# A ring of seven buffers, W loaded behind x, and a new order in the opening of a recurrent block with a coupling network

## What was changed

The ring has seven buffers instead of five: the two of `sv_`, which took W, join it. W is loaded behind the last tile of x, into four buffers of the ring as their last sums are done, and is scaled in two parts: two quarters between the global net's input and its result, two behind cycle 1 of tile 0. The weights of the global net's first layer go to `pre`. On TensorE the sums z stand between the first layers of tile 0, in another order; the eight attention groups of tile 0, which stood ahead of the tiles' loop, stand in the loop's first iteration. VectorE takes the inverse of a group behind the statistics of the next one; ScalarE's roots are placed to match. The weights of layer 2 and 3 are asked for after the third inverse, not the second, those of the global net after the fifth. The allocation of PSUM banks follows the new order.

```diff
@@ buffers
-        gw1b = sv_[1][:].bitcast(BF16)...
-        ring = [xr[0], xr[1], Zb, vs_flat, xn[2]]
+        gw1b = pre[:]...bitcast(BF16)...
+        ring = [xr[0], xr[1], Zb, vs_flat, xn[2], sv_[0], sv_[1]]
+        w_stage = [(Zb, 9), (vs_flat, 10), (sv_[0], 12), (sv_[1], 13)]
@@ SyncE
             def ring_load(i):
-                if i >= 5:
-                    sync.wait_ge(s_z, i - 4)
-                sync.dma_start(out=ring[i % 5][:, :], in_=xr_h[i]).then_inc(s_rl[i % 5], 16)
+                if i >= 7:
+                    sync.wait_ge(s_z, i - 6)
+                sync.dma_start(out=ring[i % 7][:, :], in_=xr_h[i]).then_inc(s_rl[i % 7], 16)
...
             def w_load(i):
-                if i >= 2:
-                    sync.wait_ge(s_wc, i - 1)
-                sync.dma_start(out=sv_[i % 2][:], in_=wts_h[i]).then_inc(s_wst[i % 2], 16)
+                buf, tile = w_stage[i]
+                sync.wait_ge(s_z, tile + 1)
+                sync.dma_start(out=buf[:, :], in_=wts_h[i]).then_inc(s_wst[i], 16)
...
             x_load(1)
-            ring_load(3)
-            ring_load(4)
-            w_load(0)
-            w_load(1)
-            for i in range(5, 10):
+            for i in range(3, NT):
                 ring_load(i)
-            w_load(2)
-            ring_load(10)
-            ring_load(11)
-            w_load(3)
-            for i in range(12, NT):
-                ring_load(i)
+            for i in range(4):
+                w_load(i)
@@ GpSimd
-            pool.wait_ge(s_r, 2)
+            pool.wait_ge(s_r, 3)
             pool.dma_start(out=w2b[:], in_=w2_h).then_inc(s_w2, 16)
             pool.dma_start(out=w3b[:], in_=w3_h).then_inc(s_w3, 16)
             halo(0)
-            pool.wait_ge(s_r, 4)
+            pool.wait_ge(s_r, 5)
             pool.dma_start(out=gw2b[:], in_=g2_h).then_inc(s_g2, 16)
-            pool.wait_ge(s_wc, 4)
             pool.dma_start(out=gw1b, in_=g1_h).then_inc(s_g1, 16)
@@ ScalarE
             cast_x(0)
-            root(2)
             for j in range(3):
                 snap(0, j)
+            root(2)
             gelu_u(0, 0)
...
             snap(0, 3)
-            root(3)
             for j in (2, 3):
                 gelu_u(0, j)
                 keep_u(0, j)
-            root(4)
             cast_x(1)
             cast_scan(0)
+            for g in range(3, 6):
+                root(g)
             gelu2(0, 0, 0)
             gelu2(0, 0, 1)
+            root(6)
             gelu3(0, 0)
+            root(7)
             tanh_k(0, 0)
-            for g in range(5, 8):
-                root(g)
-            evict(0, 0)
-            evict(0, 1)
             root(8)
-            evict(0, 2)
             root(9)
...
-            evict(0, 3)
...
                 tanh_k(k, 1)
+                if k == 0:
+                    for d in range(4):
+                        evict(k, d)
@@ VectorE
             stats(2)
+            normalise(1)
             inverse(2)
-            normalise(1)
             scan(0)
             stats(3)
-            inverse(3)
-            scale_w(0)
-            scale_w(1)
-            stats(4)
-            inverse(4)
-            turn(0)
-            stats(5)
-            inverse(5)
-            scale_w(2)
-            stats(6)
-            inverse(6)
-            scale_w(3)
-            for g in range(7, 10):
+            for g in range(4, 10):
                 stats(g)
-                inverse(g)
-            turn(1)
+                inverse(g - 1)
+                if g == 5:
+                    turn(0)
+            inverse(9)
...
                               op0=ALU.add, op1=ALU.mult).then_inc(s_gd, 1)
+            turn(1)
+            scale_w(0)
+            scale_w(1)
             dve.wait_ge(s_ga, 3)
...
                 cycle1(k)
+                if k == 0:
+                    scale_w(2)
+                    scale_w(3)
@@ TensorE
             z_sum(1)
-            z_sum(2)
...
             u_net(0, 0)
             u_net(0, 1)
+            z_sum(2)
             z_sum(3)
...
             u_net(0, 3)
-            for i in range(4, 7):
-                z_sum(i)
+            z_sum(4)
+            z_sum(5)
             pe.wait_ge(s_w2, 16)
             layer2(0, 0)
+            z_sum(6)
+            z_sum(7)
             pe.wait_ge(s_w3, 16)
             layer3(0, 0)
+            z_sum(8)
+            z_sum(9)
             layer4(0, 0)
-            for i in range(7, 12):
+            for i in range(10, NT):
                 z_sum(i)
-            pe.wait_ge(s_wc, 4)
-            pe.wait_ge(s_diag, 1)
-            for e in range(4):
-                attention(0, e)
-            z_sum(12)
-            z_sum(13)
-            attention(0, 4)
-            attention(0, 5)
-            z_sum(14)
-            z_sum(15)
             bank, full = empty("gz")
...
-            attention(0, 6)
-            attention(0, 7)
...
-                cut = [2, 4, 5, 6] if k + 1 < NT else [2, 4, 4, 4]
-                if k >= 1:
-                    for e in range(cut[0], cut[1]):
-                        attention(k, e)
+                cut = [2, 4, 5, 6]
+                if k == 0:
+                    cut = [0, 0, 2, 4]
+                if k == NT - 1:
+                    cut = [2, 4, 4, 4]
+                for e in range(cut[0], cut[1]):
+                    attention(k, e)
                 layer2(k, 1)
-                if k >= 1:
-                    for e in range(cut[1], cut[2]):
-                        attention(k, e)
+                if k == 0:
+                    pe.wait_ge(s_wc, 4)
+                    pe.wait_ge(s_diag, 1)
+                for e in range(cut[1], cut[2]):
+                    attention(k, e)
                 layer3(k, 1)
-                if k >= 1:
-                    for e in range(cut[2], cut[3]):
-                        attention(k, e)
+                for e in range(cut[2], cut[3]):
+                    attention(k, e)
                 layer4(k, 1)
-                if k >= 1:
-                    for e in range(cut[3], NCH):
-                        attention(k, e)
+                for e in range(cut[3], NCH):
+                    attention(k, e)
```

More of the change, by code:

```diff
@@ L83, in build_nc @@
     place(("l4", 0, 0), 2)
-    place(("a", 0, 0), 4)
-    place(("a", 0, 1), 0)
-    place(("a", 0, 2), 2)
     place("gz", 4)
@@ L90, in build_nc @@
     place("g3", 4)
-    place(("a", 0, 3), 2)
     r = (0, 2, 4, 6)
@@ L97, in build_nc @@
         place(("l2", k, 1, 1), r[3])
-        if k > 0:
+        if k == 0:
+            place(("a", k, 0), r[0])
+            place(("l3", k, 1), r[2])
+            place(("a", k, 1), r[1])
+            place(("l4", k, 1), r[3])
+            place(("a", k, 2), r[2])
+            place(("a", k, 3), r[3])
+        else:
             place(("a", k, 2), r[0])
-        place(("l3", k, 1), r[2])
-        place(("l4", k, 1), r[3])
-        if k > 0:
+            place(("l3", k, 1), r[2])
+            place(("l4", k, 1), r[3])
             place(("a", k, 3), r[1])
-        r = r[2:] + r[:2]
+            r = r[2:] + r[:2]
         if k + 1 < NT:
@@ L181, in build_nc @@
         pb = [e_(nc.psum_tensor(f"pb{i}", [P, 512], F32)) for i in range(8)]
-        gw1b = sv_[1][:].bitcast(BF16).rearrange("p (c m) -> p c m", c=NCH)
+        gw1b = pre[:].rearrange("p a b t -> p (a b t)").bitcast(BF16).rearrange("p (c m) -> p c m", c=NCH)
         vs_flat = Vs[:].rearrange("p c t -> p (c t)")
-        ring = [xr[0], xr[1], Zb, vs_flat, xn[2]]
+        ring = [xr[0], xr[1], Zb, vs_flat, xn[2], sv_[0], sv_[1]]
+        w_stage = [(Zb, 9), (vs_flat, 10), (sv_[0], 12), (sv_[1], 13)]
         z_sb = scanb[:, 0, :]
@@ L207, in build_nc @@
         s_g2 = sem("s_g2")
-        s_wst = [sem(f"s_wst{i}") for i in range(2)]
-        s_rl = [sem(f"s_rl{i}") for i in range(5)]
+        s_wst = [sem(f"s_wst{i}") for i in range(4)]
+        s_rl = [sem(f"s_rl{i}") for i in range(7)]
         s_x = [sem(f"s_x{i}") for i in range(3)]
@@ L624, in stats @@
                 for i in GROUPS[g]:
-                    dve.wait_ge(s_rl[i % 5], 16 * (i // 5 + 1))
+                    dve.wait_ge(s_rl[i % 7], 16 * (i // 7 + 1))
                     for b in range(2):
@@ L628, in stats @@
                             n = dve.bn_stats(out=bnst[:, 2 * (i % 2) + b, h, :],
-                                             in_=bl(ring[i % 5])[:, b, h * 512:(h + 1) * 512])
+                                             in_=bl(ring[i % 7])[:, b, h * 512:(h + 1) * 512])
                 n.then_inc(s_bn, 1)
@@ L704, in scale_w @@
             def scale_w(i):
-                dve.wait_ge(s_wst[i % 2], 16 * (i // 2 + 1))
+                dve.wait_ge(s_wst[i], 16)
                 for b in range(2):
                     c = 2 * i + b
-                    w = dve.tensor_scalar(out=wtsb[:, c, :], in0=bl(sv_[i % 2])[:, b, :],
+                    w = dve.tensor_scalar(out=wtsb[:, c, :], in0=bl(w_stage[i][0])[:, b, :],
```

(30 more changed lines are left out.)

## The program it belongs to

```python
xn = layernorm(x)                                   # over the 1024 features
# recurrent branch
s[t] = a * s[t-1] + (1 - a) * xn[t]                 # a = sigmoid(decay_logit)
s_out = s @ W.T + b + depthwise_conv5(xn) + conv_b
# coupling branch
gf = global_net(mean over t of xn)                  # 1024 -> 512 -> 256 -> 1, gelu, gelu, sigmoid
out = xn
for _ in range(3):
    tf = coupling_net(out)                          # 1024 -> 1024 -> 512 -> 256 -> 1, gelu x3, sigmoid
    coupling = 0.1 + range * (0.7 * gf + 0.3 * tf - 0.5) * 2
    out = out + coupling * twist(out)               # twist permutes and negates quarters of the features
y = x + s_out * silu(out)
```

## The kernel as it stood

| what | value |
|---|---|
| median of 3 runs | 746.95 us (746.76 to 747.53) |
| the profiled execution | 747.2 us |
| its span on the slowest core | 745.6 us (cores 741.3 to 745.6) |
| busy: TensorE, VectorE, ScalarE, GpSimd | 84%, 80%, 73%, 9% |
| granted TensorE clock, 40 to 60, 60 to 80, 80 to 100, 100 to 120, 120 to 140, 140 to 160 us | 0.59, 0.92, 0.84, 0.84, 0.59, 0.96 |
| DMA share in the same stretches | 1.00, 0.64, 0.90, 0.66, 0.44, 0.07 |
| busy in 60 to 120 us: TensorE, VectorE, ScalarE | 36.4, 41.7, 23.5 us |
| busy in 219 to 258 us: TensorE, VectorE, ScalarE | 38.0, 34.7, 34.1 us of 39 |

### Profiler output for the unedited kernel

One profiled execution on the slowest core, in us unless ns is written; L12 is line 12 of the kernel. 1 busy time (PEld: TensorE's weight loads), 2 busy tenths in 40 slices (PEclk: granted clock), 3 DMA queues, 4 the chain that ended last, 5 costly groups with the idle time before them and its releaser, 6 DMA issues.

```text
span 745.6 us, 16025 instructions; the slowest of 8 cores (741.3 to 745.6 us)
## 1 busy us (share of the span) xinstructions
PE 629.3 (84%) x5544; PEld 522.8 (70%) x5544; DVE 599.2 (80%) x884; ACT 541.3 (73%) x1084; POOL 69.8 (9%) x112
## 2 busy tenths in 40 slices
PE   2327565799999999999999999999999999999860
PEld 0215343578888888888888888888888888888740
DVE  1598582379898989898989898888888888887847
ACT  0016512388989898989898989797979797979561
POOL 6000000000202020202020202020202020200000
PEclk9559886799999999999999999999999999999985
DMA  8996992301555555554546454545454545440532
GB/s 143 311 271 201 289 245 81 87 16 46 84 159 82 160 85 157 82 159 86 150 86 155 88 154 88 148 94 148 95 146 96 146 94 142 91 114 9 163 58 113
DMA packets 28238, 95.48 MB, mean 128 GB/s; under 512 B 2304, under 2 KB 16640, under 8 KB 19200
## 3 DMA queue, kind: packets, MB, share of 16 engines
q0 software_dynamic: 4896, 35.13, 27.2%
q1 hardware_dynamic: 23264, 59.33, 24.7%
HBM read 67.68 MB, written 16.81 MB: 113 GB/s over the span
## 4 chain that ended last, share of the span: by engine, by line
DVE 36%; issue 26%; ACT 18%; PE 13%; DMA 5%; DVEq 1%; ACTq 0%; SPq 0%
PE pb L984 9%; ACT h L470 6%; ACT h L448 5%; DMA xr<-x_n 5%; DVE xn L801 5%; DVE bnst L628 3%; DVE pre L734 3%; DVE pre L775 3%; DVE tk L722 3%; ACT h L477 2%; ACT Us L463 2%; DVE Vs L762 2%; PE pb L998 2%; DVE pre L741 2%; DVE Zb L805 1%
## 5 line engine op out<-in xcount | busy, mean ns | idle before, releaser
L984 PE MATMUL pb<-h,w2b 128*128 128x256 bf16 x1536 | 189.1, 276 | 24.0 <-ACT h L470 14.9
L984 PEld LDWEIGHTS pb<-h,w2b 128*128 128x128 bf16 x1536 | 147.0, 99 | 59.6 <-issue 40.1
L1017 PE MATMUL pb<-svb,wtsb 128*128 128x256 bf16 x1024 | 135.7, 277 | 0.0
L1017 PEld LDWEIGHTS pb<-svb,wtsb 128*128 128x128 bf16 x1024 | 100.7, 99 | 14.5 <-issue 1.6
L470 ACT ACTIVATE h<-pre,svec_s 128x256 bf16<-128x256 f32 x256 | 109.6, 513 | 1.3 <-DVE pre L741 0.6
L477 ACT ACTIVATE h<-pb,svec_s 128x256 bf16<-128x256 f32 x192 | 82.3, 495 | 22.0 <-PE pb L984 21.2
L1022 PE MATMUL pb<-xnb,diag 128*128 128x256 bf16 x640 | 92.7, 276 | 0.0
L697 DVE TENSOR_TENSOR_SCAN scanb<-a_s,carry,xn 128x256 f32<-128x256 f32 x128 | 83.9, 728 | 0.1
L722 DVE TENSOR_SCALAR tk<-tk,c1col,c0col 128x256 f32<-128x256 f32 x48 | 19.7, 410 | 71.1 <-ACT tk L488 70.9
L1022 PEld LDWEIGHTS pb<-xnb,diag 128*128 128x128 bf16 x640 | 63.1, 99 | 8.5
L497 ACT ACTIVATE sret<-pb,bsum 128x256 f32<-128x256 f32 x128 | 51.2, 463 | 15.1 <-PE pb L1022 15.1
(11 more groups left out here) (122 smaller groups left out, 889.8 us busy)
## 6 DMA issues: line engine op xcount, KB each, us to landing
xr<-x_t POOLq DMA_DIRECT2D x15, 1024.0 KB, 9.6
y_t<-xr SPq DMA_DIRECT2D x15, 1024.0 KB, 4.1
xn<-MR SPq DMA_DIRECT2D x14, 1024.0 KB, 5.0
xn<-x_t POOLq DMA_DIRECT2D x14, 1024.0 KB, 8.9
xr<-x_n SPq DMA_DIRECT2D x7, 1024.0 KB, 21.4
sret<-w_ret_t SPq DMA_DIRECT2D x4, 1024.0 KB, 29.3
MR<-scr_stats SPq DMA_DIRECT2D x14, 256.0 KB, 7.2
xn<-x_t SPq DMA_DIRECT2D x3, 1024.0 KB, 23.4
```

The lines of the kernel that those rows point to most:

```text
L984: i = pe.matmul(out=bank[:, m * TT:(m + 1) * TT], lhsT=w2b[:, cc, e * P:(e + 1) * P], rhs=h1[c == 0][:, cc, :], start=(cc == 0), stop=(cc ...
L1017: pe.matmul(out=o, lhsT=wtsb[:, c, e * P:(e + 1) * P], rhs=svb[:, c, :], start=(c == 0), stop=False)
```

## A guess before measuring

The prediction took VectorE's chain through the sixteen tiles' statistics, z, the global net and first coupling to bound the opening. It summed -19 us before that coupling and +10 behind it to -9: 738.5 us, range 732 to 746.

## Timing with the edit

Run time went down by 0.95%.

The changed kernel takes 739.98 us (median of 4 runs, 739.4 to 741.81), the kernel before 746.86 us: a ratio of 0.9905, 95% interval 0.9893 to 0.9917, so 6.9 us less.

A forecast was written before the change was run, and what follows sets the result against it.

The forecast's parts named there:

- The shape of the sum: Whole kernel: 19 us gained ahead of cycle 1's first coupling, 10 us lost between it and tile 1's coupling.
- The first coupling comes some 18 to 19 us earlier: Opening, VectorE's chain up to cycle 1's first coupling: it would come at about 111 us instead of 130.07.
- I take back about 2 for new waits: Opening: about 2 us lost to loads of tiles 11 to 15 hanging on sums and layer 2's weights asked for later.
- The three things to leave the chain: VectorE's statistics: root wait 5.99 us, last tile's wait 5.96 us and scaling W 5.5 us all vanish, 17.5 us.
- That distance, 37.7 us: From the first coupling to tile 1's coupling: grows by about 10 us, as tile 0's attention groups move there.
- The delay of tile 1's first layer: TensorE, first coupling to tile 1's first layer: 25 to 28 us instead of 16.4, with eight attention groups ahead.
- The steady tiles keep their period: Tiles' loop after tile 1's coupling: the time per tile stays unchanged.
- The way to slower: TensorE stalls at sums between layers, gaining only 8 us, while half-clock attention costs 13: 752 us; slower had chance 0.11.

## Looking back

### Why the prediction was nearly right, with two terms off

**The main cause.** The kernel is 6.9 us faster because the first coupling of cycle 1, which every tile waits for, comes 13.95 us sooner on the core shown (116.12 instead of 130.07 us), of which 5.86 are given back behind it. Most of the 13.95 us comes with the seven buffers and W loaded behind x: with the old order of sums (TensorE's, which free a buffer), roots (ScalarE's) and inverses (VectorE's) put back, and seven buffers kept, the first coupling still comes at 118.85 us and the kernel takes 741.87 us, 0.49% less than before, so 11.2 of the 13.95 us do not need the new order. Read off the trace, two things have left VectorE's list there: the wait for the last tile, 5.96 us, whose load is now let go earlier, and the scaling of W, 5.5 us, which now stands behind the statistics. Together they come to about the 11.2 us; no run separates them. Tile 0's attention has left the opening too, which by itself, in the kernel before, brought the first coupling 1.4 us sooner, by a shorter wait for the last tile. With the new order kept and only five buffers, VectorE waits 30.3 us for tiles and the kernel takes 762.36 us, 2.1% more than before. How much the buffers and W's place in the queue each give stays open: five buffers with W behind x were tried in the new order only.

**The shape of the sum, a gain ahead of the first coupling and a loss behind it: right.** Moving tile 0's attention into the loop, alone in the kernel before, made it 0.8% slower (752.52 us). Without it the change would be worth 0.95 + 0.80%, an estimated 13 us, if the two simply add, which no run shows. The forecast of 9 us came near the 6.9 measured by some luck, though: the gain was put 4 to 5 us too large and the loss 4 us too large, and the two errors nearly cancel.

**"The first coupling comes some 18 to 19 us earlier": wrong by 4 to 5 us.** The 18 to 19 were 17.5 us for three things that leave the chain and about 3 for shorter waits for roots, less 2 for new waits. The step that failed is "I take back about 2 for new waits". The new waits measured 10.7 us, 9.72 for tile 13 and 0.96 for tile 14. I had seen that the loads of tiles 11 to 15 hang on sums between the layers, but not that the global net's weights, tiles 14 and 15 and a quarter of W then want the DMA engines at the same time; from 80 to 100 us they were 99% busy. With the global net's weights asked for at 58 instead of 79 us the wait for tile 13 was 0.97 us (and one of 3.85 us for tile 11 came up), the first coupling came at 109.72 us, near the 111 I had forecast, and the kernel took 733.86 us in one run. That the term missed by 8.7 us and the sum by 5 only is due to the shorter waits for roots, 5.1 us in all instead of about 3, and to a faster end: from the last inverse to the first coupling it is 8.19 us instead of 9.41.

**The three things to leave the chain, 17.5 us (two waits and the scaling of W): they left, but in the new order they are not worth their durations each.** The scaling of W, 5.5 us, put back as bare work into the changed kernel costs the first coupling 2.4 us (1.1 in the mean of the eight cores), since VectorE then waits 2.5 us less for tile 13. The wait for the root of tiles 8 and 9 comes back with 6.23 us when the old order is put back, and yet all that this order undoes costs 2.7 us. They stand in one chain in which the next limit, the loads, is close behind.

**"That distance, 37.7 us", from the first coupling to that of tile 1, "grows by about 10": it grew by 5.86.** Two terms were off. The delay of tile 1's first layer was forecast at 25 to 28 us and measured 24.05, against 16.44 before, so it grew by 7.6 us and not by 9 to 12. The terms given for it come to 23.1 us (16.4 less 1.7 for earlier gelus, plus 11.4 for eight groups, less 3 that fill waits); the rest up to 25 to 28 has no price of its own and was room for a slower clock ("at best"), but the groups ran at full clock: 1.42 us each, with a granted clock of 1.00 from 127 to 140 us. The gelus started 1.65 us sooner, as forecast, and some 2 us of the groups filled waits. The other term is the part behind it, which I had taken as full already: from the first layer of tile 1 to its coupling it takes 19.55 us instead of 21.30. Before, TensorE waited for ScalarE four times in that part, 1.2 us in all; in the changed kernel it runs through.

**"The steady tiles keep their period": right**, 578.0 us against 577.8 from the coupling of tile 1 to the end.

**The way to slower**, sums between the layers that hold the last loads back, happened in part: tile 13 was waited for 9.72 us, on top of a larger gain, but 5.4 of these came with the place of the weights; the attention ran at full clock (1.42 us a group), not at half (2.73 us a group behind the global net in the kernel before, granted clock 0.50).

### What to carry to other kernels

When several waits leave one chain, their durations do not add up: ask what stands next behind each, here the loads, and price the chain by that. When buffers are let go by work that stands behind other work, count all transfers that then fall together, those of other queues too: 1.25 MB of weights asked for 20 us earlier took the wait for one tile from 9.72 to 0.97 us, put 3.85 us ahead of another, and brought the first coupling 6.4 us sooner. And an order that releases buffers later needs more of them: the same order was 0.95% faster than before with seven and 2.1% slower with five (which part of the order asks for the seven was not tried). Last, compare all cores before a difference of 1 us in one trace is called an effect: with each inverse put back directly behind its statistics the core shown was 1.3 us later, the mean of the eight cores 0.1 us earlier.

### What the runs showed of the hardware that was not expected

A root between gelus costs ScalarE one table load each way, but nothing more. ScalarE's timeline of the changed kernel around the root of tiles 10 and 11 (start, busy time, line, operation):

```profile
84.73 1.28 ACT L431 ACT_TABLE_LOAD   x1 [2.23 <-DVE sd L633]
86.02 0.20 ACT L431 ACTIVATE sd<-sd 128x4 f32<-128x4 f32 x1
86.24 1.28 ACT L479 ACT_TABLE_LOAD   x1
87.54 0.84 ACT L479 ACTIVATE h<-pb,svec_s 128x256 bf16<-128x256 f32 x2
```

The load takes 1.28 us, and the function behind each load and the load behind the root begin within 0.02 us. The Trainium skill (ScalarE: Activation LUTs, What ACT_TABLE_LOAD costs) gives about 1.28 us for the load, which the trace agrees with, and another 1.38 us of drain for every switch, which these rows do not show. VectorE's wait for a root behind such a load was 1.68 us at several places, and 0.40 us for one that needed no load: the difference is the load. An inverse one group later hides that wait.
